# Attention in a two-block conditioned sequence kernel: other places for a sum product, a PSUM copy and three VectorE steps

**Profiler page.** One profiled execution on the slowest core, in us unless ns is written; L12 is line 12 of the kernel. 1 busy time (PEld: TensorE's weight loads), 2 busy tenths in 40 slices (PEclk: granted clock), 3 DMA queues, 4 the chain that ended last, 5 costly groups with the idle time before them and its releaser, 6 DMA issues.

```text
span 3014.7 us, 41315 instructions
## 1 busy us (share of the span) xinstructions
PE 2903.9 (96%) x15018; PEld 1916.3 (64%) x15018; DVE 2005.2 (67%) x3559; ACT 1514.6 (50%) x2756; POOL 1804.0 (60%) x797
## 2 busy tenths in 40 slices
PE   4899999999999998999999999999999999999997
PEld 2787788888888886745555555555555555555456
DVE  7873322222234555688888888888888888888539
ACT  3552233232233321156666666666666666666644
POOL 2676310011110342158888898889888888988864
PEclk8899999999999999999999999999999999999999
DMA  5443100000001666485668866687765778665668
GB/s 218 158 149 126 43 29 1 28 29 28 28 28 43 224 216 213 174 192 120 130 143 177 184 140 129 133 184 158 162 137 127 159 168 179 132 140 123 147 187 295
DMA packets 155050, 405.64 MB, mean 135 GB/s; under 512 B 12101, under 2 KB 30505, under 8 KB 134342
## 3 DMA queue, kind: packets, MB, share of 16 engines
q0 software_dynamic: 22608, 164.64, 27.4%
q1 hardware_dynamic: 132248, 238.41, 25.6%
HBM read 144.51 MB, written 92.31 MB: 79 GB/s over the span
## 4 chain that ended last, share of the span: by engine, by line
PE 51%; DVE 2%; ACT 1%; issue 1%; DMA 1%; POOL 1%; SPq 0%; DVEq 0%; POOLq 0%; ACTq 0%
PE psum L1712 16%; PE psum L1724 15%; PE psum L1697 15%; PE psum L1752 3%; ACT probs L1803 1%; DVE part_max L1833 1%; DMA p_att_lo<-att_parts 1%; PE psum L37 1%; PE psum L39 1%; PE psum L38 1%; POOL pair L1948 0%; ACT v_out L1793 0%; DVE p_h L2138 0%; DVE p_h L2132 0%; PE psum L1703 0%
## 5 line engine op out<-in xcount | busy, mean ns | idle before, releaser
L1803 ACT ACTIVATE probs<-psum 128x512 f32<-128x512 f32 x2048 | 1051.9, 613 | 551.4 <-PE psum L1712 546.1
L1833 DVE TENSOR_REDUCE part_max<-psum 128x1 f32<-128x512 f32 x1984 | 1218.8, 680 | 118.9 <-PE psum L1697 112.8
L1948 POOL TENSOR_TENSOR pair<-probs 128x2048 f32<-128x2048 f32 x255 | 1196.6, 4737 | 135.1 <-ACT probs L1803 127.8
L1712 PE MATMUL psum<-queries,keys 128*128 128x512 f32 x2048 | 844.1, 414 | 12.0 <-ACT probs L1803 5.6
L1697 PE MATMUL psum<-keys,queries 128*128 128x512 f32 x1984 | 798.2, 403 | 5.4
L1712 PEld LDWEIGHTS psum<-queries,keys 128*128 128x128 f32 x2048 | 383.4, 188 | 354.7 <-issue 213.4
L1724 PE MATMUL psum<-probs,values 128*32 128x512 f32 x4096 | 494.6, 600 | 0.0
L1697 PEld LDWEIGHTS psum<-keys,queries 128*128 128x128 f32 x1984 | 373.7, 188 | 117.3 <-DVE part_max L1833 48.7
L1077 DVE TENSOR_TENSOR h_lo<-w_stage,h_hi 128x512 fp32r<-128x512 f32 x128 | 99.7, 780 | 486.8 <-ACT h_hi L986 486.7
L979 ACT ACTIVATE w_stage<-psum,b_col 128x512 f32<-128x512 f32 x128 | 88.3, 690 | 482.5 <-PE psum L39 482.5
L1724 PEld LDWEIGHTS psum<-probs,values 128*32 128x32 f32 x4096 | 107.1, 109 | 235.5 <-ACT probs L1803 138.8
(11 more groups left out here) (337 smaller groups left out, 3713.7 us busy)
## 6 DMA issues: line engine op xcount, KB each, us to landing
pair<-pair POOLq DMA_DIRECT2D x157, 1024.0 KB, 7.4
queries<-q_parts SPq DMA_DIRECT2D x96, 256.0 KB, 5.3
keys<-k_parts SPq DMA_DIRECT2D x42, 512.0 KB, 10.9
s_x<-in_x_dram SPq DMA_DIRECT2D x8, 1024.0 KB, 7.7
s_y<-in_x_dram SPq DMA_DIRECT2D x8, 1024.0 KB, 5.4
y_rows<-s_y SPq DMA_DIRECT2D x8, 1024.0 KB, 4.7
q_parts<-qk_hi SPq DMA_DIRECT2D x32, 256.0 KB, 2.0
q_parts<-qk_lo SPq DMA_DIRECT2D x32, 256.0 KB, 2.3
```

Of the source, the lines that this page charges most:

```text
L1712: nc.tensor.matmul(psum[:, SC + unit % 3, :], keys[place(count)[0]][:, h, kt * P:(kt + 1) * P], queries[count % NQ][:, h, :], start=True, ...
L1803: act.activation(probs[tile % NPROB][:, h, :], psum[:, SC + unit % 3, :], ACT.Exp).then_inc(exp_ready, 1)
L1833: dve.tensor_reduce(part_max[:, h * TT + qt, kc:kc + 1], max_slot(), AX.X, ALU.max).then_inc(max_read, 1)
L1948: pool.tensor_tensor(pair[number % NPAIR][:, :, :], probs[2 * number % NPROB][:, :, :], probs[(2 * number + 1) % NPROB][:, :, :], ALU.add) ...
```

**Old kernel.**

| | before |
|---|---|
| time, median of 3 runs | 3010.51 us (3005.28 to 3012.9) |
| the profiled execution: its time, its span | 3016.48 us, 3014.7 us |
| busy share of the span: PE, PEld, DVE, ACT, POOL | 96%, 64%, 67%, 50%, 60% |
| 2000 to 2200 us: PE, DVE, ACT, POOL busy of 200 us | 199.13, 170.71, 132.15, 177.90 us |
| 2000 to 2200 us: granted TensorE clock | 1.00 |
| chain that ended last: PE | 51% |

**Reference program.**

```python
def _L1_cond_ref(hidden, w, ..., num_heads):            # hidden (2, 2048, 512), 16 heads
    h = _sln(hidden, w, ln_g, ln_b, Wg, bg, Wb, bb)
    qkv = (h @ Wqkv.T + bqkv).reshape(B, N, num_heads, hd, 3)
    q, k, v = ...                                       # each (B, 16, N, 32)
    energy = jnp.einsum('bhqd,bhkd->bhqk', q, k)
    att = jax.nn.softmax(energy, axis=-1) / D ** 0.5
    out = jnp.einsum('bhqk,bhkd->bhqd', att, v)
    ...
```

**Change tried.** It moves four things in the order of the queues; no arithmetic changes. `total` goes from behind the two value products of its tile to between them. `copy_out` goes from behind the third exponential of a block's second tile (kt 1) to behind the second. VectorE's `turn_sums` goes from the end of tile 7 to tile 9, and `invert` and `spread_inverse` from the ends of tiles 8 and 9 to tile 11, each to behind the tile's second search reduction. GpSimd's `normalise` goes from pair 5 to pair 6.

```diff
@@ tensor
                 if h == 1:
                     if tile % 2 == 1 and tile >= AV_LAG:
                         weigh(tile - 3)
+                        if tile in SUMMED_AT:
+                            total(SUMMED_AT[tile])
                         weigh(tile - 2)
-                    if tile in SUMMED_AT:
-                        total(SUMMED_AT[tile])
                     if WP_AT <= tile < WP_AT + KT:
                         turn_weight(tile - WP_AT)
@@ scalar
                 act.activation(probs[tile % NPROB][:, h, :], psum[:, SC + unit % 3, :], ACT.Exp).then_inc(exp_ready, 1)
-                if count > 0 and kt == 1 and h == 2:
+                if count > 0 and kt == 1 and h == 1:
                     copy_out(count - 1)
@@ vector
                 find(s)
             if tile in SUMMED_AT:
                 gather(SUMMED_AT[tile])
+            if count > 0 and kt == 9:
+                turn_sums(count - 1)
+            if count > 0 and kt == 11:
+                invert(count - 1)
+                spread_inverse(count - 1)
             for s in found[2:]:
                 find(s)
             if WP_AT <= tile < WP_AT + KT:
                 split_weight(tile - WP_AT)
-            if count > 0 and kt == 7:
-                turn_sums(count - 1)
-            if count > 0 and kt == 8:
-                invert(count - 1)
-            if count > 0 and kt == 9:
-                spread_inverse(count - 1)
@@ gpsimd
-            if p == 5 and count > 0:
+            if p == 6 and count > 0:
                 normalise(count - 1)
```

**Estimate beforehand.** The order of TensorE's queue was taken to set attention's time, ScalarE and VectorE only just keeping up. 0.29 + 0.44 + 0.24 = 0.97 us a block, over 30 or 31 blocks: 3010.5 - 30 = 2980 us, range 2970 to 2994.

**After the run.** The kernel needs nearly the same time, 0.41% less.

| | before | after |
|---|---|---|
| time, median (range, runs) | 3010.8 us (3005.28 to 3015.66, 9) | 2999.27 us (2994.59 to 3000.49, 9) |
| ratio after / before, 95% interval | | 0.9959, 0.9951 to 0.9968 |
| the profiled execution: its time, its span | 3016.48 us, 3014.7 us | 2999.27 us, 2997.5 us |
| busy share PE, PEld, DVE, ACT, POOL | 96%, 64%, 67%, 50%, 60% | 96%, 64%, 67%, 50%, 60% |
| chain that ended last: PE, POOL, DMA | 51%, 1%, 1% | 12%, 21%, 13% |

The kernel became 11.5 us faster, where 30 were forecast; the interval of the ratio lies clear of 1. The profiled execution of before was itself slower than all nine in the table, so its 17 us to the profiled one of after are not the gain.

What follows compares the result with a forecast made beforehand.

Steps and rivals of the forecast that it cites:

- The rounds: Attention: two tiles from one stretch of value products to the next; plain 5.75 us, with gaps on ScalarE and VectorE.
- the copy: ScalarE's copy in attention: moved beside the next score product, it should cost 0.1 us instead of 0.39.
- the two transposes: VectorE's turn and spread, 0.44 us too many each: turn gains 0.44 in its gap, spread gains 0.24.
- the spread: VectorE's spread, moved with the reciprocal into a gap already cut: 0.2 us of its 0.44 expected to stay.
- The sums cost nothing: Sums of exponentials cost TensorE the same 0.87 us between value products as behind them: no gain.
- The named way to a slower kernel: Round of tile 11: VectorE lags, TensorE waits 1.3 us for its ring of banks; 0.33 us net loss a block, 3020 us.
- 0.97 us a block, over 30 or 31 blocks about 30 us: Attention's summed gain: copy 0.29, turn 0.44, spread 0.24 us a block, times the number of blocks.

**Why the prediction was wrong.**

The kernel went from 3010.8 to 2999.3 us, 11.5 us, where 30 us and a range of 16 to 40 us were forecast. The main cause: moving GpSimd's `normalise` (the multiplication of a block's output) from pair 5 to pair 6 (a block has the pairs 0 to 7 of its 16 tiles), together with shorter blocks, makes GpSimd late at the changes of group, and TensorE's sums of exponentials then wait for its accumulating DMAs, the folds. With `normalise` alone put back the kernel took 2987.3 us, 12 us less, of the 18.5 us that were missing. The prediction put this move at nothing, without a word on it.

**The rounds: right.** The forecast said that TensorE, ScalarE and VectorE work in rounds of two tiles, that the copy and the two transposes lengthen three rounds of a block by 0.39, 0.44 and 0.44 us, and that in the gaps during the value products they would cost 0.1, 0 and 0.2 us. They cost 0.03, 0.04 and 0.30 us, so the spread was the term most off, and the undisturbed block went from 50.14 to 49.20 us, 0.94 us where 0.97 was forecast. With the copy alone moved the kernel took 2999.2 us, 10.3 us less than before; with the copy's and VectorE's moves together, and nothing else of the change, 2987.2 us, 22 us less.

**"The sums cost nothing": right for TensorE.** Setting the sums of exponentials between the value products was forecast to change nothing. With the sums and `normalise` put back the time was 2987.2 us, with `normalise` alone put back 2987.3 us. What the forecast did not see is that a sum begins 0.86 us earlier and that it has a deadline to keep: its fold must have landed. In the tightest block of the kernel before, counted from the copy of the output out of PSUM, the fold landed 36.1 us in and the sum began at 36.6 us. Half a microsecond was all that was free, and the waits do not show it: they tell of 0.3 us waited, and not of what was left.

**The named way to a slower kernel did not come.** It was that VectorE, with reciprocal and spread moved to tile 11, would hold up TensorE by 1.3 us a block there. That round is 0.30 us longer in the plain blocks.

**The step that failed: "0.97 us a block, over 30 or 31 blocks about 30 us", with no term for GpSimd.** The gain of a block was multiplied by the number of blocks, as if the other engines had time to spare in every one. GpSimd had little: between 2000 and 2200 us of the kernel before it was busy for 177.9 of 200 us, VectorE for 170.7. Its chain is serial: it adds pairs (4.7 us each), issues a fold, and where two folds follow each other in the same sum it may issue the second only when the first has landed. Five folds are one block. The shortest time from a fold to the fifth behind it is 46.2 us in the kernel with `normalise` put back inside such a wait, and 47.4 us in the kernel after, where it stands behind it. Estimated from these, the room to catch up in is 3.9 us a block before (50.1 less 46.2), 3.0 with `normalise` put back (49.2 less 46.2) and 1.8 us after (49.2 less 47.4). In the traces no block of before is too long, with `normalise` put back three are, by 3 us together, and after six are, by 11 us together; with `normalise` alone moved in the kernel before (2.7 us of room) it is one, by 1.2 us. At a change of group the keys' loads stretch the fold of a block's pair 2 from 7 us to 12 to 16 us. This is the course of the last of these changes, in the kernel after: first GpSimd and its fold, then TensorE (L1930 is the issue of a fold, L1752 the sum).

```profile
2458.06 4.59 POOL L1947 TENSOR_TENSOR pair<-probs 128x2048 f32<-128x2048 f32 x1
2462.95 0.86 POOL L1930 DMA_DIRECT2D pair<-pair  x1 [0.30 <-POOL pair L1947]
2463.56 9.44 POOL L1947 TENSOR_TENSOR pair<-probs 128x2048 f32<-128x2048 f32 x2
2473.30 0.86 POOL L1930 DMA_DIRECT2D pair<-pair  x1 [0.30 <-POOL pair L1947]
2478.88 4.52 POOL L1947 TENSOR_TENSOR pair<-probs 128x2048 f32<-128x2048 f32 x1 [4.72 <-DMA pair<-pair]
```

```profile
2473.45 1.07 PE L1724 MATMUL psum<-probs,values 128*32 128x512 f32 x8
2478.78 1.93 PE L1752 MATMUL psum<-pair,att_ones 128*32 128x512 f32 x8 [4.27 <-DMA pair<-pair]
2480.49 1.93 PE L1724 MATMUL psum<-probs,values 128*32 128x512 f32 x8
```

GpSimd never waits for exponentials here: it is behind. The fold issued at 2462.95 us lands 15.8 us later, and TensorE stands for 4.27 us. Counted from each block's copy, the fold landed 40.4 us in and the sum could have begun at 35.7 us: 4.7 us late, and the block is 7.5 us too long (56.65 us). The same subtraction gives two more long blocks: landed at 37.5 us, 1.8 us late, block 1.8 us too long; landed at 36.3 us, 0.6 us late, block 0.6 us too long. In two others TensorE waited for another fold of the block, and the sum began 0.9 and 0.7 us late in blocks 0.9 and 0.7 us too long.

The Trainium skill says in "DMA: Bandwidth & Descriptors", section "Issuing engines are not separate DMA queues", that transfers started by different engines run on the same 16 DMA engines and interleave. The traces agree: the same fold of 1 MB (pair 2) takes 7.0 us by itself and 12.3 to 15.8 us beside the loads of keys; with these left out it took 9.1 us at most, and the kernel 2986.6 us.

**What is left of the 30 us.** Even with `normalise` and the sums put back, 22 us were gained by the medians and not 30. In the two traces (one execution each) it is 27.8 us from the first copy to the last, but the profiled execution of before was 7.0 us slower than the median that this kernel is compared with (3009.5 us), and the other one was 2.0 us faster than its own. What is missing in the blocks shows in two places. One block at the last change of group is 1.6 us too long. And the last block gains nothing: 51.06 us, against 51.20 before, though with the copy alone moved it took 47.81 us. Here GpSimd is late once more, in the kernel with `normalise` and the sums put back:

```profile
2811.38 0.87 POOL L1930 DMA_DIRECT2D pair<-pair  x1 [0.30 <-POOL pair L1947]
2825.09 0.87 POOL L1930 DMA_DIRECT2D pair<-pair  x1 [7.01 <-issue]
2830.60 3.14 ACT L1803 ACTIVATE probs<-psum 128x512 f32<-128x512 f32 x6 [2.51 <-issue]
```

The two folds stand 13.7 us apart and not 7.5, beside three loads of 1 MB each for the stage behind attention, and ScalarE stands 2.51 us; by the program it may overwrite `probs` only when GpSimd has added the old contents, and it goes on about when the first addition behind the second fold ends. In the kernel before the distance is 14.0 us and the stand 2.45 us; with `normalise` alone moved in the kernel before, 11.5 and 0.63 us (block 48.81 us); with the copy alone moved, 10.1 us and no stand. So this loss is there without the change too, and the block varies by up to 3.4 us with it; why the distance varies was not tested. The remaining 3 to 4 us are of the size of the scatter between runs (before: 3005.3 to 3015.7 us) and stay open.

**What to carry to other kernels.**

Before multiplying the gain of one round by their number, write down for each other serial chain (here GpSimd with its accumulating DMAs) its own shortest period and compare it with the new one: here 3.9 us of room in 50 became 1.8 when the loop was shortened by 0.9 and the chain lengthened by 1.2, and that was too little to work off in time a DMA that landed 5 to 9 us later than usual. In this kernel a step that stood inside a wait was free, and one place further it cost its whole length (1.24 us), so every line of a diff wants its own term in the sum, also the one that looks like bookkeeping. When the chain of waits that ended last moves from one engine to others (here from PE 51% to POOL 21% and DMA 13%) while busy shares stay the same, look for blocks of unequal length.

**What the runs showed of the hardware.**

A wait of TensorE of 4.27 us cost more than its length. The windows of the kernel after around the long wait (busy us of each engine, then the granted clock, the DMA share and GB/s):

```profile
2465.00:2470.00 5.00, 5.00 (x30) 2.61 (x29) 4.90 (x10) 3.30 (x7) 5.00 (x2) 1.00 0.97 191
2475.00:2480.00 5.00, 1.22 (x8) 0.40 (x12) 0.35 (x1) 0.00 (x0) 1.12 (x1) 0.78 1.03 213
2480.00:2485.00 5.00, 5.00 (x19) 2.33 (x12) 1.92 (x3) 1.27 (x3) 4.28 (x3) 0.54 0.26 52
2485.00:2490.00 5.00, 5.00 (x31) 2.70 (x30) 3.84 (x8) 3.28 (x7) 5.00 (x2) 1.00 0.97 198
```

The granted clock was 1.00 (2.4 GHz) ahead of the wait, 0.54 on average in the 5 us behind it, so at the lower level of 1.2 GHz for most of them, and 1.00 again after that. Eight value products took 1.93 us there and 1.07 us ahead of the wait. An estimate from the granted clock, 0.50 from the end of the wait (2478.78) to 2480 us and 0.54 in the 5 us behind: half of 1.2 us and 0.46 of 5 us were lost, 2.9 us. That is the 2.8 us by which the block, 7.5 us too long, exceeds the 4.7 us that the fold came late; the folds that came 0.6 and 1.8 us late made their blocks no longer than that. The Trainium skill states in "TensorE: Matmul & The Clock Gate", Part 1, that TensorE's clock is at the lower level by default and that activity releases it; this wait and what followed it agree.
